# First k projections in a PSUM bank of their own, local tables and weight loaded early, and new lists of order, in an eight-core transformer kernel

**Profile.** The page is one execution under the profiler, slowest core; times in us unless marked ns, Lnnn a source line. Parts: engine busy times, 40 slices in busy tenths (PEclk is TensorE's granted clock), DMA queues, the critical chain, the costliest instruction groups (busy, mean ns, idle before and its releaser), DMA issues. The chain is left out here.

```text
span 447.2 us, 10444 instructions; the slowest of 8 cores (441.4 to 447.2 us)
## 1 busy us (share of the span) xinstructions
PE 393.2 (88%) x3772; PEld 277.8 (62%) x3772; DVE 338.0 (76%) x758; ACT 297.5 (67%) x603; POOL 186.9 (42%) x288
## 2 busy tenths in 40 slices
PE   3599797899997999989889979998999989988895
PEld 2454343456885767556545657776877677767694
DVE  6488697886318465888798979999999898866655
ACT  1514475786435534765477779999999988978642
POOL 6776141110001111122176768692949391841202
PEclk9887897999999999999899999999999999999999
DMA  7922311000000211452001043101010101001000
GB/s 194 252 59 44 87 39 39 4 3 1 2 0 1 75 46 29 105 152 63 15 3 29 1 108 97 38 1 37 8 32 1 39 2 37 1 14 38 2 13 23
DMA packets 26529, 19.42 MB, mean 43 GB/s; under 512 B 4176, under 2 KB 23120, under 8 KB 26480
## 3 DMA queue, kind: packets, MB, share of 16 engines
q1 hardware_dynamic: 23888, 17.59, 15.4%
q10 hardware_dynamic: 2592, 1.18, 1.1%
HBM read 8.60 MB, written 0.52 MB: 20 GB/s over the span
## 5 line engine op out<-in xcount | busy, mean ns | idle before, releaser
L586 DVE TENSOR_REDUCE attention_row_max<-psum 128x2 f32<-128x512 f32 x128 | 81.6, 684 | 21.7 <-PE psum L501 20.9
L630 ACT ACTIVATE attention_prob<-psum 128x512 f32<-128x512 f32 x128 | 71.8, 596 | 37.3 <-PE psum L531 31.6
L1466 POOL TENSOR_TENSOR local_qk<-local_terms 128x256 f32<-128x256 f32 x64 | 47.0, 756 | 24.0 <-DVE local_terms L1293 23.9
L1478 POOL TENSOR_TENSOR local_rlength<-local_length_held,base_minus_half 128x8 f32<-128x8 f32 x32 | 54.0, 1686 | 2.7
L1418 ACT ACTIVATE local_prob_q<-psum,local_bias,local_rlength 128x128 f32<-128x128 f32 x128 | 48.3, 463 | 4.3 <-DVE local_bias L1328 3.9
L531 PE MATMUL psum<-attention_q_stack,attention_k_stack 64*128 64x256 bf16 x256 | 42.3, 285 | 8.7 <-DMA attention_q_stack<-attention_max_rows 6.8
L85 PE MATMUL psum<-network_hid,network_h_parts 128*128 128x512 f32 x192 | 46.8, 397 | 1.2 <-DVE network_whole L928 1.2
L85 PE MATMUL psum<-local_w_qkv_parts,local_shifted_parts 128*128 128x512 f32 x144 | 45.2, 425 | 2.1 <-DVE local_shifted_parts L90 1.3
L501 PE MATMUL psum<-attention_k_stack,attention_q_stack 64*128 64x256 bf16 x256 | 42.1, 291 | 4.8 <-DVE attention_row_max L586 3.8
L85 PEld LDWEIGHTS psum<-network_hid,network_h_parts 128*128 128x128 f32 x192 | 35.3, 188 | 10.5 <-DVE network_whole L928 1.6
L1293 DVE TENSOR_TENSOR local_terms<-psum,local_rotary 128x512 f32<-128x512 f32 x64 | 41.0, 681 | 1.1 <-ACT local_squares L1377 1.1
(11 more groups left out here) (199 smaller groups left out, 953.5 us busy)
## 6 DMA issues: line engine op xcount, KB each, us to landing
attention_q_stack<-attention_qk_part SPq DMA_DIRECT2D x48, 64.0 KB, 2.3
attention_k_stack<-attention_qk_part SPq DMA_DIRECT2D x30, 64.0 KB, 2.0
local_v_middle<-local_v SPq DMA_DIRECT2D x12, 132.0 KB, 2.3
local_w_qkv<-in_local_w_qkv SPq DMA_DIRECT2D x2, 768.0 KB, 6.7
attention_k_stack<-attention_qk_part ACTq DMA_DIRECT2D x18, 64.0 KB, 3.0
network_whole<-in_ffn_h SPq DMA_DIRECT2D x1, 1024.0 KB, 9.5
network_hid<-in_ffn_h SPq DMA_DIRECT2D x1, 1024.0 KB, 12.8
gated_w<-in_gated_w SPq DMA_DIRECT2D x2, 384.0 KB, 3.9
```

What stands on the lines that cost most here:

```text
L586: self.nc.vector.tensor_reduce(self.row_max[m % 2][:, :, 2 * u + e], self.scores_q[e], AX.X, ALU.max).then_inc(self.max_found, 1)
L630: self.nc.scalar.activation(self.prob[u % 4][:, e, :, :], self.scores_k[e], ACT.Exp, scale=float(HD) ** -0.5).then_inc(self.exp_done, 1)
L1466: nc.gpsimd.tensor_tensor(to[:, :, e, :], own[:, :, e, :], other[:, :, 1 - e, :], ALU.add).then_inc(self.added, 1)
L1478: nc.gpsimd.tensor_tensor(self.rlength[m % T_RING][:, use, :], self.length2_held[:, use, :], self.consts["minus_half"][:, 0:LHEADS], ALU.p ...
```

**Starting point.**

- time, median of 3 runs: 448.92 us (448.66 to 451.04)
- the profiled execution's own time: 448.96 us
- span of its slowest core: 447.2 us (all cores 441.4 to 447.2)
- PE busy: 393.2 us (88%)
- DVE busy: 338.0 us (76%)
- ACT busy: 297.5 us (67%)
- POOL busy: 186.9 us (42%)
- mean granted TensorE clock of the slowest core: 0.969

**Task.**

```python
# layer 0
y = softmax(rot(q) @ rot(k).T / sqrt(8)) @ v        # 16 heads of 8, q, k, v = x @ w_qkv
x = layernorm(y @ w_proj + x)
h = silu((x @ w1.T) * s1) * ((x @ w2.T) * s2)       # hidden 512
h = gelu((h @ h1.T) * t1); h = gelu((h @ h2.T) * t2)
x = layernorm((h @ w3.T) * s3 + x)
# layer 1
x = layernorm(attention(x; 16 heads of 8, biases) + x)
for d in range(2):                                  # "local" and "gated"
    q, k, v = split(shift_token(x) @ wqkv[d])       # 8 heads of 64
    q, k = rotary_xpos(l2norm(q) * qs, l2norm(k) * ks)
    x = x + local_attention(q, k, v, window=64) @ wo[d]
    a, g = split(layernorm(shift_token(x)) @ w1[d] + b1[d])
    x = x + (a * gelu(g)) @ w2[d] + b2[d]
x = layernorm(x + its input to the loop)
```

**Modification.** Four things are done. The k projections of sequences 0 to 3 of the first attention and of 6 and 7 (the last two of the second) go to PSUM bank 6, where q stays in bank 5. The rotary table, mask, scale and the first local weight lie in memory beyond the network's, so they are loaded without a wait, and what is made of them is written once the network's first hidden product of the last chunk is done (parts_free); the output weights are loaded in a step of their own. The loads of the network's weights are cut into steps, and the first filler matmuls multiply a tile of ones, made on the core, in bank 7 instead of the loaded identity in bank 6. All five lists are laid anew. Of the lists the first lines of each are shown, and for VectorE and ScalarE the lines in which the first local weight is cast and split (the first prep0): amid the steps of the second attention before, near the network's last steps after.

```diff
 REST_BY_DVE = (0, 4, 6)
+K_IN_OWN_BANK = (0, 1, 2, 3, 6, 7)
...
         self.misc_bf = self.misc.bitcast(BF16)
+        self.k_bank = bank(6)
...
         self.weights_made = sems("weights_made")
-        self.misc_left = None
+        self.misc_left = self.k_left = None
...
+    def projected(self, m, which):
...
+        return self.k_bank if which and m in K_IN_OWN_BANK else self.misc
...
             for which in range(2):
-                self.take_misc(pe, (self.qk_taken, 2 * m + which + 1))
-                mm = nc.tensor.matmul(self.misc[:, 0:SEQ], self.w_qk[layer][:, which, :], x, start=True, stop=True)
+                to, taken = self.projected(m, which), (self.qk_taken, 2 * m + which + 1)
+                if to is self.misc:
+                    self.take_misc(pe, taken)
+                else:
+                    if self.k_left:
+                        pe.wait_ge(*self.k_left)
+                    self.k_left = taken
+                mm = nc.tensor.matmul(to[:, 0:SEQ], self.w_qk[layer][:, which, :], x, start=True, stop=True)
                 if layer == 0:
-                    mm = nc.tensor.matmul(self.misc[:, SEQ:2 * SEQ], self.w_qk[0][:, 2 + which, :], x, start=True, stop=True)
+                    mm = nc.tensor.matmul(to[:, SEQ:2 * SEQ], self.w_qk[0][:, 2 + which, :], x, start=True, stop=True)
...
                         dve.wait_ge(self.cos_sin_in, 16)
-                    nc.vector.tensor_tensor(self.qk_terms[:, which, :, :], self.misc.rearrange("p (e t) -> p e t", e=2),
+                    nc.vector.tensor_tensor(self.qk_terms[:, which, :, :], self.projected(m, which).rearrange("p (e t) -> p e t", e=2),
...
                     at_least(act, self.rest_done, m)
-                    nc.scalar.activation(self.qk[:, which, :], self.misc[:, 0:SEQ], ACT.Identity,
+                    nc.scalar.activation(self.qk[:, which, :], self.projected(m, which)[:, 0:SEQ], ACT.Identity,
...
             sp.dma_start(to, w[n] if n in ("w1", "w2") else w[n].rearrange("(b p) n -> p b n", p=P)).then_inc(arrived, 16)
+            if n != "w1":
+                yield
...
                         pe.wait_ge(*self.banks_handed)
+                        pe.wait_ge(self.before.qk_taken, 2 * BATCH)
...
     def sync(self, sp):
-        self.load(sp)
+        for step in self.load(sp):
+            yield
...
 class LocalAttention:
-    def __init__(self, nc, sb, late, sems, psum, banks, consts, src, x1T, weights, x_ready, region_free, late_free, turn_free,
+    def __init__(self, nc, sb, late, sems, psum, banks, consts, src, x1T, weights, x_ready, beyond, parts_free, region_free, late_free, turn_free,
...
         self.nc, self.consts, self.src, self.x1T, self.weights = nc, consts, src, x1T, weights
-        self.x_ready, self.region_free, self.late_free = x_ready, region_free, late_free
+        self.x_ready, self.parts_free, self.region_free, self.late_free = x_ready, parts_free, region_free, late_free
...
         self.banks_handed = None
-        self.w_qkv, self.w_qkv_parts = sb("w_qkv", [P, 3, INNER]), sb("w_qkv_parts", [P, 2, 3, INNER], F32R)
+        self.w_qkv_parts = sb("w_qkv_parts", [P, 2, 3, INNER], F32R)
         self.wo = [sb(f"wo{i}", [P, PAIRS, D]) for i in range(2)]
-        self.rotary_plain = sb("rotary_plain", [P, 2, 2, 2, LHD])
         self.rotary = [sb(f"rotary{i}", [P, 2, 2, 2, LHD]) for i in range(2)]
-        self.dim_scale = [sb(f"dim_scale{i}", [P, 2, LHD]) for i in range(2)]
...
-        self.mask_plain = self.terms[0][:, 0, :].rearrange("p (b n) -> p b n", b=2)
...
+        sb.end = max(sb.end, beyond)
+        self.w_qkv, self.rotary_plain = sb("w_qkv", [P, 3, INNER]), sb("rotary_plain", [P, 2, 2, 2, LHD])
+        self.dim_scale = [sb(f"dim_scale{i}", [P, 2, LHD]) for i in range(2)]
+        self.mask_plain = sb("mask_plain", [P, 2, SEQ])
...
-        self.w_in, self.tables_in, self.ready, self.tables_made, self.rotary_made = sems(
-            "w_in", "tables_in", "ready", "tables_made", "rotary_made")
+        self.w_in, self.wo_in, self.tables_in, self.ready, self.tables_made, self.rotary_made = sems(
+            "w_in", "wo_in", "tables_in", "ready", "tables_made", "rotary_made")
...
-    N_TABLE_LOADS, N_TABLES = 6, 1
+    N_TABLE_LOADS, N_TABLES = 4, 1
...
     def load_tables(self, sp):
-        sp.wait_ge(*self.region_free)
         w = self.weights[0]
-        for to, of in ((self.rotary_plain[:, :, :, :, :], w["rotary"]), (self.mask_plain, w["mask"])):
+        for to, of in ((self.rotary_plain[:, :, :, :, :], w["rotary"]), (self.mask_plain[:, :, :], w["mask"])):
...
         for layer in range(2):
-            sp.dma_start(self.wo[layer][:, :, :], self.weights[layer]["wo"].rearrange("(b p) n -> p b n", p=P)).then_inc(self.tables_in, 16)
...
+    def load_out(self, sp):
+        sp.wait_ge(*self.parts_free)
+        for layer in range(2):
+            sp.dma_start(self.wo[layer][:, :, :], self.weights[layer]["wo"].rearrange("(b p) n -> p b n", p=P)).then_inc(self.wo_in, 16)
...
                     if layer == 0:
-                        pe.wait_ge(*self.banks_handed)
+                        for wait in self.banks_handed:
+                            pe.wait_ge(*wait)
...
             else:
+                if m == 0:
+                    pe.wait_ge(self.wo_in, 16 * 2)
...
         if layer == 0:
-            dve.wait_ge(*self.region_free)
-            for parts in self.shifted_parts:
-                nc.vector.memset(parts[HALF:P, :, 0:1].bitcast(F32), 0.0).then_inc(self.ready, 1)
+            dve.wait_ge(*self.parts_free)
             dve.wait_ge(self.tables_in, 16 * self.N_TABLE_LOADS)
-            nc.vector.tensor_copy(self.mask[:, :, :], self.mask_plain).then_inc(self.tables_made, 1)
+            nc.vector.tensor_copy(self.mask[:, :, :], self.mask_plain[:, :, :]).then_inc(self.tables_made, 1)
...
         yield
+        if layer == 0:
+            dve.wait_ge(*self.region_free)
+            for parts in self.shifted_parts:
+                nc.vector.memset(parts[HALF:P, :, 0:1].bitcast(F32), 0.0).then_inc(self.ready, 1)
+            yield
...
         nc = self.nc
+        if layer == 0:
+            act.wait_ge(*self.parts_free)
...
 ORDERS = {
     "sync": one_by_one(
-        "network 1, project0 6, peaks0 1, project1 1, peaks0 1, project0 3, peaks0 2, project0 3, peaks0 4, project1 "
-        "4, peaks1 1, project1 2, peaks1 1, loads 1, peaks1 1, project1 3, peaks1 1, project1 2, peaks1 1, project1 "
-        "1, peaks1 3, prep0 2, loads 1, gated0 1, prep0 1, gated1 1, prep0 1, gated2 1, prep1 1, gated3 1, prep1 1, "
-        "gated4 1, prep1 1, gated5 1, gated4 1, prep1 1, gated5 1, gated6 1, gated7 1"),
+        "network 2, project0 3, network 1, project1 1, project0 1, network 1, peaks0 1, project0 2, peaks0 1, "
+        "project0 3, peaks0 2, project0 3, peaks0 1, loads 1, peaks0 3, project1 3, peaks1 1, project1 3, peaks1 2, "
+        "project1 3, peaks1 1, loads 1, project1 2, peaks1 1, project1 1, peaks1 3, prep0 1, loads 1, prep0 1, gated0 "
+        "1, prep0 1, gated1 1, prep0 1, gated2 1, prep1 1, gated3 1, prep1 1, gated4 1, prep1 1, gated5 1, prep1 1, "
+        "gated4 1, gated5 1, gated6 1, gated7 1"),
     "tensor": one_by_one(
-        "project0 3, busy0 4, project0 2, busy0 1, project0 1, busy0 4, rank0 2, busy0 2, rank0 2, busy0 1, rank0 2, "
-        "busy0 1, rank0 2, busy0 1, rank0 2, busy0 1, rank0 2, peaks0 1, busy0 1, rank0 2, project0 1, rank0 2, prob0 "
-        "1, project0 1, rank0 2, prob0 2, peaks0 1, rank0 1, prob0 2, rank0 1, project0 1, rank0 2, prob0 1, rank0 1, "
...
+        "project0 1, busy0 2, project0 2, busy0 6, project0 1, busy0 3, project0 2, busy0 5, rank0 12, peaks0 1, "
+        "rank0 2, project0 1, rank0 1, prob0 2, rank0 1, project0 1, prob0 1, rank0 1, prob0 1, rank0 1, peaks0 1, "
+        "prob0 1, rank0 2, prob0 1, rank0 1, project0 1, rank0 2, prob0 1, values0 1, rank0 1, prob0 2, rank0 1, "
...
     "vector": one_by_one(
-        "project0 3, rests0 1, project0 1, rests0 2, project0 2, network 1, rank0 14, project0 1, rank0 2, project0 "
-        "1, rank0 8, project1 1, rank0 2, project0 1, rank0 4, values0 1, rank0 2, project0 1, rank0 8, values0 1, "
...
-        "rank1 6, project1 1, rank1 1, rests1 1, rank1 4, values1 1, rank1 1, rests1 1, project1 1, prep0 1, values1 "
...
+        "project0 4, rests0 3, project0 2, rank0 14, network 1, project1 1, rank0 2, project0 2, rank0 9, project0 1, "
+        "rank0 5, values0 1, rank0 2, project0 1, rank0 8, values0 1, rank0 3, close0 1, rank0 3, values0 1, rank0 6, "
...
+        "rank1 1, prep0 1, rank1 8, tail 1, rank1 2, tail 2, rank1 2, project1 1, rank1 1, tail 1, rank1 3, project1 "
...
     "scalar": one_by_one(
-        "project0 1, network 1, project0 1, network 3, stacks0 1, network 1, project0 2, network 1, stacks0 1, "
-        "network 1, stacks0 1, network 3, project0 3, peaks0 1, prob0 3, peaks0 1, prob0 1, project0 1, prob0 1, "
...
```

(26 more changed lines are left out.)

**Outcome.** The kernel now needs 2.5% less time.

| | before | changed |
|---|---|---|
| median | 449.81 us (4 runs) | 438.34 us (4 runs, 435.57 to 440.13) |
| ratio to before | | 0.9752, 95% interval 0.9709 to 0.9796 |
| spans of the cores | 441.4 to 447.2 us | 429.2 to 435.8 us |
| granted clock, mean of the slowest core | 0.969 | 0.965 |

The kernel became faster by 11.5 us, by the ratio 2.5%; the forecast was 5 us and its range ended at 439.0. Where a later kernel is compared, the ratio is to executions of the kernel before on the same chip. Medians in us are over all executions of a kernel; ratios leave out the slow ones, in which cores ran at a lower clock.

What follows compares the result with a forecast made beforehand. A chain of single steps was taken to bound the start, and late local-weight work to delay the second attention. Terms 4.5 + 2.5 = 7 us, about three quarters kept (5 us), from 448.9 to 443.8 us, range 439.0 to 449.0.

Steps and rivals of the forecast that it cites:

- the middle: Second attention: loading the first local weight early moves its waits and work into the network stage; 2.5 us on the path.
- The start: Chain of single steps before the ranking matmuls and first row maximum; that maximum should come 4.5 us earlier.
- k in its own bank: Start: the first k projection no longer waits for VectorE to empty q's bank; chain about 1.8 us sooner.
- the earlier cast of the second part: Start, ScalarE: second bf16 part cast right after the first stacks, ahead of weight casts and DMA issues; 2 to 3 us.
- the scaling of w3 behind the row maxima: Start, VectorE: w3 scaling (1.96 us) moves behind 14 maxima; up to 2 us, partly hidden under the stacks' landing.
- About three quarters: Whole sum: part of the 7 us is given back in the reordered, full pipeline; 5 us kept.
- The last 100 us: End of kernel: no gain claimed; the reordering of the last 200 us was named only as a risk.
- The filler: Start, TensorE: filler matmuls begin sooner, which can only help the clock, 0.89 and 0.83 in the first two stretches.
- The rival of the forecast: New lists put an engine before a wait, e.g. in the network stage: 5 us lost, 2 gained, 452 us; slower 0.13.

**Why the prediction was wrong: right sign, less than half the size.**

The forecast was 5 us faster, 443.8 us, range 439.0 to 449.0; the kernel took 438.34 us against 449.81, 0.9752 of the kernel before (0.9709 to 0.9796).

**Main cause of the outcome.** The loads of the local stage's tables and first weight, and the work on them, left the second attention, and the new lists could use what that freed. With these loads put back behind the network's end and their cast and split back to their old places, all else as changed, the kernel fell back to 0.9959 of before (0.9926 to 0.9993): 2.1 of the 2.5% were gone. Neither the early loads and work nor the new lists do it alone: the former on the old lists gave 0.9911 of before, with the bank and the filler as well 0.9904, the latter without them 0.9959, and the changed kernel has 0.9752.

The place of the gain is read from the lead: how much earlier the same instruction starts than in the kernel before, median of the eight cores. Each attention has 64 row maxima. From the 81st to the 113th (174 to 214 us before) the lead rose by 5.8 us in the changed kernel. It fell by 4.2 with loads and work put back, and rose by 0.9 with the loads early and only the work put back (0.9848 in time). So 5.1 us came with the loads and 4.9 with the work. Both shares hold a knock-on: where these were put back TensorE ran short of work, and its granted clock fell (medians of 0.64 to 0.81 from 186 to 202 us with both put back), while the median stayed at 1.00 in the kernel before and in the changed one. Against the kernel before, the gain here is 5.8 us and not 10.

**The step that failed most: the middle, put at 2.5 us and a quarter of it taken off.** It gained 5.8 us. Two things were missed.
- The loads were priced only by the wait for them (2.71 us on ScalarE, 1.79 on VectorE). Their other price was paid by the pieces of q and k that attention lays by DMA at the same time: 4.6 and 4.8 us to land instead of 2.0 and 2.4, with the DMA engines 97% busy from 190 to 194 us on the slowest core. With loads and work put back under the new lists, the wait for the weight itself was only 0.87 us on the slowest core, yet VectorE stood 5.37 us at one place, behind a TensorE that stood for transfers into these stacks. The Trainium skill, in "DMA: Bandwidth & Descriptors", section "Rules for kernel authors", says that transfers issued from SP, ACT and GpSimd run on the same 16 DMA engines and interleave; the traces agree, as pieces issued by SyncE and by ScalarE slowed alike while SyncE's 768 KB load was in flight.
- The new lists were given no gain of their own here, only a risk. On the old lists the early loads and work alone gained 2.9 us in this stretch (0.9911 of before in time), which is close to the 2.5 forecast; the other 2.9 came with the new order. It runs the second attention's first exponentials under the network's tail, 8.2 us earlier than before while the row maxima were only 2.1 us ahead. That the gain comes from this head start is argued and not shown; with late loads it was 10.4 us, and the row maxima had no lead left by the 113th.

**The start: the chain was right for the first sequence, and cut short.** The claims were that k in its own bank brings the chain 1.8 us forward, the earlier cast of the second part 2 to 3, and the scaling of w3 behind the row maxima up to 2, 4.5 us together. The first row maximum came 7.2 us sooner.
- The bank: with k back in the shared bank the first row maximum came 1.3 us later than in the changed kernel, and 1.7 to 1.9 later than in two other kernels with the same start. That is about as priced.
- The cast came 3.8 us sooner (medians 17.9 and 14.1 us), more than the 2 to 3.
- The scaling of w3 did not hold the first row maximum before: VectorE had finished and stood 0.26 us for TensorE. It does so once the ranking comes sooner: with the bank on the old lists the first ranking matmul came 2.5 us sooner and the row maximum 1.3.
- Left out was that TensorE's list has the second sequence's projections ahead of the first ranking matmul. Before, they stood 4.30 us for ScalarE to copy v out of the shared bank; in the changed kernel 1.05 us. From the cast to the first ranking matmul it took 8.3 us before, 5.0 in the changed kernel and 5.7 with k in the shared bank, so 3.3 us of the 7.2 lie there.

About three quarters were to be kept (3.4 us); 2.8 were, at the end of the first attention. So this part of the sum was nearly right by luck, through two misses that cancel. Of the 4 us that were lost, 3 are gone by the 17th row maximum, the second sequence's first: it needs that sequence's stacks, and their last piece landed at 35.0 us against 34.8 before, so no sooner. Moving the loads of w3, scales and s3 and the scaling of w3 later did not save them: the first exponential came 2.6 us sooner, the 17th row maximum no sooner (0.7 to 1.0 us behind that landing on every core), and the 33rd 1.7 later, as the scaling now stood amid the second sequence's row maxima. What takes the last 1 us stays open, and it is no more than what kernels with the same start differ by.

**The bank and the lists.** The bank and the filler on the old lists brought nothing in time (0.9904 against 0.9911): 1.3 us at the first row maximum, none at the 64th. With the new lists the bank kept 1.9 us there. A freed bank was worth what the order behind it could use.

**The last 100 us: called a risk, and a gain of 3 us.** The lead went from 7.3 to 10.3 us between the 65th and the last local exponential in the changed kernel; it rose by 2.8 to 3.1 us in four other kernels with the new lists, and by no more than 0.3 in the two with the old. That ties it to the new order; which of its moves does it was not tried.

**The filler "can only help the clock": wrong.** The granted clock of the two first stretches of 30 us fell from 0.89 and 0.83 to 0.85 and 0.75.

In sum, by leads: start 2.8, network -0.7, middle 5.8, then -0.6, and 3.0 in the last 100 us, 10.3 us. Forecast were 3.4, nothing, 1.9, nothing and nothing, which is 5.3 and was rounded to 5 (448.9 less 5 is 443.9, not 443.8). The rival of the forecast, 452 us because the tables' and weight's work sits inside a stage full of matmuls, did not come: that work had no idle time ahead of it there, and the lead from the 64th to the 81st row maximum, across its new place, fell by 0.7 us, as in the two kernels that left the work late (0.6 and 0.8).

**What to carry to other kernels.**

Price a load by what travels with it too: compare the time to landing of the small transfers inside and outside the stretch, and look at the DMA share there, before you count only the wait for the load itself. Where loads and their follow-up work can be taken out of a stage that one engine paces, do both, and lay the order anew with them; here the parts alone were worth 0.9% on the old order, and the new order without them 0.4%, together 2.5%. Follow the lead of the same instruction from stage to stage before you carry an early gain into the sum.

**What the runs showed of the hardware beyond expectation.**

**Filler earlier at the start, and a lower clock behind it.** Granted clock, median of the eight cores:

```
                         0-15   15-30  30-45  45-60 us
before                   1.00   1.00   0.77   1.00
old lists, shared bank   1.00   1.00   0.77   1.00
old lists, bank + ones   0.94   0.73   0.77   1.00
new lists, shared + ones 1.00   0.81   0.56   0.94
changed                  1.00   0.70   0.52   1.00
```

A mean of 0.52 means that TensorE was nearly all of that stretch at 1.2 GHz, its lower level. The second and third kernel differ in the bank of k and the filler of ones in bank 7, which starts its matmuls earlier; the fall from 1.00 to 0.73 comes with these. It is not simply more matmuls. On the old lists the earlier filler was over sooner, and TensorE then stood idle for 6.8 to 8.7 us, against 3.5 to 4.3 before, ahead of the second sequence's projections; the clock fell in that idle time, at 12 to 14 us. In the changed kernel it stood idle there for 0.6 to 1.5 us, and the clock fell only at 20 to 22 us and stayed low until 44 us. The fourth kernel has the filler and the new lists with k in the shared bank, so the bank is not needed for the fall. What else brings it in the changed kernel was not tried.

**Transfers slow each other across queues.** While SyncE's loads of 256 and 768 KB were in flight, 64 KB pieces issued by ScalarE took 4.8 us to land in the kernel before and 5.8 us with the loads put back late under the new lists, and 2.4 us in the changed kernel.

**The clock fell behind an idle TensorE in the middle too.** With the new lists, but loads and work put back late, TensorE was busy for 1.83 of 4 us from 186 us on, and the granted clock was 0.62, 0.81 and 0.50 in the three next stretches of 4 us, on the same core.
